# Cross-attention on one core: the sixth block's key sums loaded before the wait for the fold, and key sums formed one step per chunk

## The diff under test

SyncE loads block 5 (the sixth) ahead of the wait for the folded sums. GpSimd's four operations on a block's key sums are issued one per chunk of the first pass, each after a wait for that chunk's exponential; before, they followed each other without such a wait.

```diff
                 if h == 0:
-                    for b in range(2, 5):
+                    for b in range(2, 6):
                         load_forms(pair, b)
                 sp.wait_ge(quad_sums_ready, t + 1)
                 for i in range(QUADS):
                     sp.dma_start(quad_rows[:, i, :], quad_sums[i * SQ:(i + 1) * SQ, :]).then_inc(quad_rows_loaded, 16)
 
                 if h == 0:
-                    for b in range(5, 7):
-                        load_forms(pair, b)
+                    load_forms(pair, 6)
...
-            def form_keys(b):
+            def form_keys(b, step):
...
+                if step == 0:
+                    pool.wait_ge(ctx_loaded[b], 16)
+                    pool.wait_ge(chunk_loaded, 16)
+                    pool.wait_ge(turned_ctx_loaded[b % 2], 48 * (b // 2 + 1))
+                    if b > 0:
+                        pool.wait_ge(c_forms_ready, b)
+                    nc.gpsimd.tensor_tensor(out=forms[one, :, 0:2, :], in0=as_is[one, :, :, :],
+                                            in1=turned[one, :, :, :], op=ALU.add).then_inc(c_form_step, 1)
+                    return
+                pool.wait_ge(c_form_step, 3 * b + step)
+                if step == 1:
...
-            for b in range(FULL_BLOCKS):
-                form_keys(b)
+            for c in range(FORM_STEPS * FULL_BLOCKS):
+                pool.wait_ge(probs_ready, c + 1)
+                form_keys(c // FORM_STEPS, c % FORM_STEPS)
```

More of the change, by code:

```diff
@@ L83, in cross_attention_kernel @@
     LEFT_BEHIND = 7
-    FORM_COLS = 2 * 3 * P
+    FORM_COLS, FORM_STEPS = 2 * 3 * P, 4
     assert NQH == 2 and BLOCKS == 13 and TAIL_CHUNKS == 3 and QT == 8
@@ L574, in form_keys @@
                 forms = c_forms[:, b % 2, :].rearrange("p (i f k) -> p i f k", i=2, f=3)
[L575 to L587, removed]
@@ L588, in form_keys @@
-                pool.wait_ge(c_form_step, 3 * b + 3)
-                nc.gpsimd.tensor_tensor(out=forms[two, :, 2, :], in0=turned[two, :, 0, :], in1=turned[two, :, 1, :],
-                                        op=ALU.add).then_inc(c_forms_ready, 1)
+                if step == 0:
[7 more added lines that the diff above has]
+                    return
@@ new lines, in form_keys @@
+                pool.wait_ge(c_form_step, 3 * b + step)
+                if step == 1:
+                    nc.gpsimd.tensor_tensor(out=forms[two, :, 0, :], in0=as_is[two, :, 1, :], in1=turned[two, :, 0, :],
+                                            op=ALU.subtract).then_inc(c_form_step, 1)
+                elif step == 2:
+                    nc.gpsimd.tensor_tensor(out=forms[two, :, 1, :], in0=as_is[two, :, 0, :], in1=as_is[two, :, 1, :],
+                                            op=ALU.add).then_inc(c_form_step, 1)
+                else:
+                    nc.gpsimd.tensor_tensor(out=forms[two, :, 2, :], in0=turned[two, :, 0, :], in1=turned[two, :, 1, :],
+                                            op=ALU.add).then_inc(c_forms_ready, 1)
```

## What the kernel has to compute

```python
Q = (x @ W_Q); K = (ctx @ W_K); V = (ctx @ W_V)      # x 1024x128, ctx 6404x128, 16 heads of 64
scores = einsum('bhqd,bhkd->bhqk', Q, K) / 8
context = einsum('bhqk,bhkd->bhqd', softmax(scores), V)
out = context @ W_O + x
out = (out - mean(out)) / sqrt(var(out) + 1e-5)
```

## The kernel as it stood

| | |
|---|---|
| time, median of 3 runs | 1603.39 us (1603.27 to 1603.54) |
| the profiled execution's own time | 1603.11 us |
| its span in the trace | 1601.3 us |
| TensorE (PE) matmul busy | 1586.4 us, 99% |
| VectorE (DVE) busy | 1346.4 us, 84% |
| ScalarE (ACT) busy | 929.7 us, 58% |
| GpSimd (POOL) busy | 294.5 us, 18% |

### Its profile

One profiled execution on the slowest core, in us unless ns is written; L12 is line 12 of the kernel. 1 busy time (PEld: TensorE's weight loads), 2 busy tenths in 40 slices (PEclk: granted clock), 3 DMA queues, 4 the chain that ended last, 5 costly groups with the idle time before them and its releaser, 6 DMA issues.

```text
span 1601.3 us, 43898 instructions
## 1 busy us (share of the span) xinstructions
PE 1586.4 (99%) x19164; PEld 1028.4 (64%) x19164; DVE 1346.4 (84%) x1397; ACT 929.7 (58%) x1080; POOL 294.5 (18%) x313
## 2 busy tenths in 40 slices
PE   9999999999999999999999999999999999999998
PEld 4576666666666666666666666666666666666435
DVE  7898798887988878887798878888788887898877
ACT  4345566556555556656566566565666555656653
POOL 4842012120121201202022021120111102111000
PEclk9999999999999999999999999999999999999999
DMA  6320002010110001100011000110011100110000
GB/s 214 94 76 31 11 22 69 12 31 11 42 58 2 30 22 39 51 2 31 21 49 41 2 31 21 59 32 2 30 32 49 32 2 30 32 59 22 9 1 15
DMA packets 31618, 56.68 MB, mean 35 GB/s; under 512 B 7120, under 2 KB 13392, under 8 KB 31424
## 3 DMA queue, kind: packets, MB, share of 16 engines
q1 hardware_dynamic: 31136, 53.51, 10.6%
q10 hardware_dynamic: 288, 0.33, 0.1%
HBM read 48.02 MB, written 5.30 MB: 33 GB/s over the span
## 4 chain that ended last, share of the span: by engine, by line
PE 93%; DVE 3%; DMA 2%; issue 1%; SPq 1%; ACT 0%; DVEq 0%; ACTq 0%
PE s_ps L661 41%; PE o_ps L678 41%; PE w_ps L727 5%; PE w_ps L744 2%; DMA c_forms<-forms_dram 2%; DVE sums L1114 1%; SPq L485 1%; PE w_ps L758 1%; PE w_ps L763 1%; PE w_ps L780 1%; DVE quad_sums L1168 1%; PE w_ps L779 1%; PE w_ps L759 0%; PE w_ps L776 0%; PE w_ps L765 0%
## 5 line engine op out<-in xcount | busy, mean ns | idle before, releaser
L975 ACT ACTIVATE probs<-s_ps 128x1024 f32<-128x1024 f32 x801 | 820.6, 1025 | 619.2 <-PE s_ps L661 611.7
L1114 DVE TENSOR_TENSOR sums<-sums,probs 128x1024 f32<-128x1024 f32 x785 | 986.3, 1256 | 123.1 <-ACT probs L975 89.8
L678 PE MATMUL o_ps<-probs,v_all 64*64 64x512 f32 x6408 | 927.2, 589 | 0.0
L661 PE MATMUL s_ps<-q_sb,k_all 64*64 64x512 f32 x6408 | 924.7, 589 | 0.0
L678 PEld LDWEIGHTS o_ps<-probs,v_all 64*64 64x64 f32 x6408 | 412.4, 133 | 219.1 <-issue 89.3
L661 PEld LDWEIGHTS s_ps<-q_sb,k_all 64*64 64x64 f32 x6408 | 401.2, 133 | 202.0 <-issue 76.7
L614 POOL TENSOR_TENSOR crossed<-crossed 128x128 f32<-128x128 f32 x84 | 43.6, 519 | 721.3 <-ACT crossed L993 721.3
L1071 DVE TENSOR_REDUCE v_all<-w_ps 128x512 f32<-128x1024 f32 (+2 forms) x103 | 122.0, 1184 | 41.8 <-PE w_ps L727 41.6
L727 PEld LDWEIGHTS w_ps<-wv_sb,ctx_all 64*64 64x64 f32 x3176 | 110.4, 133 | 42.6 <-issue 16.6
L727 PE MATMUL w_ps<-wv_sb,ctx_all 64*64 64x128 f32 x3176 | 117.3, 269 | 0.0
L991 ACT ACTIVATE crossed<-w_ps 64x384 f32<-64x384 f32 x168 | 81.6, 486 | 24.2 <-PE w_ps L765 22.0
(11 more groups left out here) (115 smaller groups left out, 686.1 us busy)
## 6 DMA issues: line engine op xcount, KB each, us to landing
c_forms<-forms_dram SPq DMA_DIRECT2D x84, 384.0 KB, 3.1
forms_dram<-c_forms SPq DMA_DIRECT2D x12, 384.0 KB, 2.6
inv_sum<-inv_dram SPq DMA_DIRECT2D x30, 128.0 KB, 2.8
attn<-in_ctxT SPq DMA_DIRECT2D x24, 128.0 KB, 3.3
ctx_all<-in_ctxT SPq DMA_DIRECT2D x11, 256.0 KB, 5.3
quad_rows<-quad_sums SPq DMA_DIRECT2D x60, 4.0 KB, 1.8
c_forms<-in_ctxT SPq DMA_DIRECT2D x12, 64.0 KB, 2.4
x_sb<-in_x SPq DMA_DIRECT2D x1, 512.0 KB, 10.1
```

The lines of the kernel that those rows point to most:

```text
L661: last = nc.tensor.matmul(s_ps[part(half), u % 2, head * QH:(head + 1) * QH], k_all[part(head), c * P + half * DH:c * P + (half + 1) * DH] ...
L678: last = nc.tensor.matmul(o_ps[part(head), rows, :], v_all[part(rows), key_chunk(t, c, head), part(head)], probs[part(rows), u % RING, hea ...
L975: nc.scalar.activation(probs[:, u % RING, :], s_ps[:, u % 2, :], ACT.Exp, scale=SCALE).then_inc(probs_ready, 1)
L1114: nc.vector.tensor_tensor(out=sums[0:rows, t % 2, :], in0=sums[0:rows, t % 2, :], in1=probs[0:rows, u % RING, :], op=ALU.add).then_inc(sum ...
```

## On the chip

Change in run time: -0.49%.

| | before | after |
|---|---|---|
| time, median of 6 runs each | 1603.33 us (1602.12 to 1603.74) | 1595.40 us (1594.66 to 1596.15) |
| the profiled execution's own time | 1603.11 us | 1594.82 us |
| its span | 1601.3 us | 1593.0 us |
| GpSimd busy | 294.5 us | 284.6 us |
| VectorE busy | 1346.4 us | 1344.2 us |

The kernel is faster: the ratio of after to before is 0.9951, 95% interval 0.9938 to 0.9964.

A forecast was written before the change was run, and what follows sets the result against it. The prediction took TensorE to bound the kernel nearly everywhere and summed 1603.4 - 5.8 + 0.9 - 0.5 = 1598.0 us, with 1596.6 to 1601.8 us for 8 times in 10.

The forecast's parts named there:

- Where the gain comes from: SyncE at the fold: the sixth block's load starts behind four row transfers; moved ahead, it lands well before TensorE wants it.
- What seven waits cost, 5.8 us: TensorE's seven waits for key sums, one for each pair after the first, counted as gone: 5.8 us in total.
- 0.9 us given back to new waits for VectorE: Around the fold: VectorE is busier and the old wait let it catch up; new waits on it cost about 0.9 us.
- 0.5 us from thinning out GpSimd's steps: First pass: one step per chunk thins out slowed VectorE additions, saving 0.5 us of TensorE's 0.7 us wait.
- The feared slowdown of VectorE: First pass: spread steps lengthen some 30 more additions, 19 us; TensorE waits 13 us, about 1611 us; chance of slower 0.05.

## Afterwards

### Why the prediction was wrong in size

The main cause of the measured gain of 7.93 us is SyncE's order: the sixth block's load stood behind four small transfers whose issuing takes 2.46 us, and came too late for TensorE once in each of seven pairs. With that order changed alone the kernel took 1595.72 us against 1604.20 us for the kernel before beside it, a ratio of 0.9948, which is the whole gain. With GpSimd's steps changed alone it took 1603.86 us, a ratio of 0.9996.

- **Where the gain comes from: right.** The forecast named the seven waits, the row transfers ahead of the load as their cause, and the load's landing in time once it is moved. All seven waits are gone. With the load moved ahead of the four issues alone, still behind the wait for the fold, the kernel took 1595.55 us, the same as with the whole move.
- **What seven waits cost, 5.8 us: wrong, the mis-sized term.** The forecast took the idle time in TensorE's list of waits as the loss. Measured from the start of the product ahead of each wait to the start of the scores behind it, the seven stretches shrank from 16.74 us to 9.07 us, by 7.67 us. The list counts idle time from the modelled end of the last matmul, and misses some 0.27 us for each wait, since in an unbroken stream the next group starts 0.86 us after a product that is 1.08 us long. With the load held back until the row transfers had landed, the listed idle time grew from 5.77 to 11.11 us and the extra stayed at 0.28 us for each wait: a fixed amount, not a share. The traces agree in kind with what the Trainium skill says in "TensorE: Matmul & The Clock Gate", sections "Single matmul latency" and "Back-to-back issue gap": the latency of a single matmul is longer than the spacing of matmuls that follow each other. An estimate from that page's two formulas at the full clock, of which the first is for bf16 and this kernel is in float32, would be 398 / 2.4 - 2.5 = 163 ns for each break; the measured 0.27 us decides. "Perfetto Trace Analysis", section "Tensor Engine Instruction (MATMUL, LD_WEIGHTS)", of the Trainium skill says that a matmul's end in a profile is computed, not observed. The records here agree with that, as groups of 1.08 us follow each other every 0.86 us.
- **0.9 us given back to new waits for VectorE: wrong.** The forecast took VectorE, busier around the fold, to need the time that the old waits gave it. No new wait came. At the second pair's sixth block VectorE is done at 241.38 us and TensorE starts at 241.56 us, and the list shows no wait there. The forecast had no row for this term.
- **0.5 us from thinning out GpSimd's steps: not confirmed.** TensorE's wait in the first pass fell from 0.71 us to 0.33 us in the trace, but the end of the first two passes moves by more between kernels that don't have the steps (206.70 to 208.11 us). The steps alone made no difference that can be measured.
- **The feared slowdown of VectorE: did not come.** The forecast's way to a slower time was that the spread steps lengthen some 30 more additions. VectorE's additions took 31.91 us in the second half of the first pass before and 30.84 us after. From 25 to 90 us the slowest is as slow as before (2.13 us), and the median fell from 1.39 to 1.33 us. Past 104 us, where some steps now fall, VectorE's busy time in the next 100 us rose from 81.17 to 82.33 us only.

Together: 7.67 us from the waits and no term back, where the forecast had 5.8 - 0.9 + 0.5 = 5.4 us. The profiled spans differ by 8.3 us. Of the 0.6 us that remain, nearly all lies ahead of the first of the seven waits: the end of the first two passes came at 206.72 us after and at 207.28 us before. As this point moves by more between kernels without the steps, no cause is shown for it.

### What to carry to other kernels

In this kernel a wait that breaks a dense stream of matmuls cost 0.27 us more than its listed idle time. So measure a wait from the start of the group ahead of it to the start of the group behind it, and compare with the same stretch where no wait falls. On a queue that issues in program order, look at what stands ahead of a late load: four tiny transfers cost it 2.46 us here, and a load whose buffer is already free can be issued ahead of them. A term for "new waits that may appear" needs a row that shows how much room is left; here, at the place looked at, the room was 0.18 us and it was enough.

### What was not expected of the hardware

A wait of about 2 us can also cost TensorE its clock. With GpSimd's steps changed alone, one of the seven waits was 1.95 us long, and the busy time by stretch around its end shows it (start and end us, length, busy us of PE, PEld, DVE, ACT and POOL with instruction counts; then the granted clock as a share of full speed, the DMA share and GB/s):

```profile
1218.00:1220.00 2.00, 0.20 (x8) 0.23 (x12) 1.90 (x3) 0.18 (x1) 0.00 (x0) 1.00 0.33 131
1220.00:1222.00 2.00, 2.00 (x28) 0.98 (x26) 1.93 (x6) 1.35 (x4) 0.08 (x1) 0.70 0.02 4
1222.00:1224.00 2.00, 2.00 (x13) 0.67 (x9) 0.07 (x1) 0.92 (x1) 0.84 (x2) 0.50 0.15 47
1224.00:1226.00 2.00, 2.00 (x32) 1.54 (x28) 0.79 (x2) 1.02 (x1) 0.00 (x0) 0.95 0.30 96
```

After the idle stretch TensorE was at work again from 1219.80 us on; then the granted clock fell to 0.50, the lower of its two levels (1.2 GHz). TensorE's timeline there has a group of eight products that is followed after 1223.13 - 1221.43 = 1.70 us, where it took 0.86 us at full clock:

```profile
1221.43 2.01 PE L682 MATMUL o_ps<-probs,v_all 64*64 64x512 f32 x8
1223.13 1.61 PE L665 MATMUL s_ps<-q_sb,k_all 64*64 64x512 f32 x8
```

That pair took 198.03 us against 194.10 us without a wait: 3.93 us, of which 1.95 us are listed idle and 0.26 us the fixed extra. The other 1.7 us are the clock's: the three granted shares below 1.00 fall short of it by 0.30, 0.50 and 0.05, over 2 us each, which makes 1.7 us too. With the load held back until the row transfers had landed, a wait of 1.93 us did the same, while one of 2.06 us in the same run, and the 1.83 us of the kernel before, kept the clock at 1.00. So the length alone does not decide, and what else does stays open. The times of the kernel before reach from 1602.52 to 1606.50 us on the chip of the experiments, and those of the two kernels without the seven waits there from 1594.78 to 1596.15 us; that the clock makes this spread is likely, but those runs have no trace that shows it.
